# Vision tower of two layers on 8 cores: images in halves, constants split, attention's banks for the second expert stage, a token-major last sum, and new orders

## The chip, the cores and the metric

The kernel runs on all 8 cores of one Trainium2 chip. Each core works on 16 of the 128 images, with no exchange between cores. The time is that of the slowest core, in microseconds of the device. A core has five queues of instructions, each in program order, which wait for each other through semaphores: TensorE (PE in the profile, its weight loads shown as PEld), VectorE (DVE), ScalarE (ACT), GpSimd (POOL) and SyncE (SP), which here issues all transfers.

## The reference, cut

```python
def reference(x, ...):                                   # x: 128 images of 64 x 1000
    h = gelu(unfold(x, width=25, step=12) @ tok_weight + tok_bias)   # (128, 82 tokens, 64)
    h = h + attn0(layernorm(h), Wq, Wk, Wv, Wo)          # relu(causal logits) / row count
    h = h + moe0(layernorm(h), ...)                      # router MLP, best 2 of 6, three-layer experts
    h = h + attn1(layernorm(h), ...)                     # compressed q and kv, rope, causal softmax
    return h + moe1(layernorm(h), ...)                   # tokens + best 2 of 8, gelu experts

def moe1(tokens, router_w, w1, b1, w2, b2):
    rw, re = top_k(softmax(tokens @ router_w.T), 2); rw = rw / rw.sum(-1)
    combine = zeros((N, 8)).at[arange(N)[:, None], re].set(rw)
    out = tokens
    for e in range(8):
        out = out + combine[:, e:e+1] * (gelu(tokens @ w1[e] + b1[e]) @ w2[e] + b2[e])
    return out
```

## The kernel before, in words

The 16 images of a core are worked on in four quarters `c` of four images. An image gives 82 tokens of 64 numbers. In the feature-major form a tile has 128 rows (64 features of an even and of an odd image) and 164 columns (2 pairs of images x 82 tokens); in the token-major form it has 82 rows and 4 x 64 columns. The only transfers are the inputs and the four results.

For each quarter the stages are: 13 `taps` (the unfolding, as 26 matmuls that add up in one PSUM bank), `gelu` and `store` (token-major h); layer norm 0; the first attention (`ra_turn` to `ra_mix`, `ra_add`); layer norm 1; the first experts (`router`, `logits`, the routing on VectorE, `layer1`, `layer2`, then `turn_combine`, `copy_combine`, `spread`, `weigh`, `sum_bias`, `sum_pair`, `copy_sum`, `turn_sum`, `residual`); layer norm 2; the second attention (`sa_turn` to `sa_mix`, `sa_add`); layer norm 3; and the second experts, with the same functions and `i = 1`, but no `router` and no `layer2`.

In an expert stage the combine weights (82 tokens x experts, in several bf16 parts) are turned by `turn_combine` (L846) into PSUM, copied by ScalarE (`copy_combine`, L500), and spread over the hidden rows by a matmul with a selection matrix (`spread`, L864); VectorE multiplies them in (`weigh`, L1330). `sum_bias` opens the sum over experts and `sum_pair` (L876) adds a pair of experts. ScalarE copies the sum (`copy_sum`, L504), TensorE turns it to token-major (`turn_sum`, L883), and VectorE adds the residual (`residual`, L1337).

The order of work is written out by hand for each engine, as a list of such calls; a call waits on its semaphores, and holds up all that stand behind it on its engine. On VectorE the layer norms and routings are generators, and `go(norm[i][c], n)` runs `n` more steps of one.

The eight PSUM banks have fixed uses: banks 0 and 1 taps and hidden layers, 2 and 3 second layers and spreads, 4 the combine weights, the sum (columns 0 to 163) and the turned sum (columns 256 to 511) of both expert stages, 5 the expert inputs and logits, 6 and 7 the attentions. As bank 4 carries all three, `turn_combine` of a quarter waits until the residual of the quarter before has been added (L844).

Warming matmuls on a blank tile fill the time until data comes: `warm_up` (L672), `warm_until` (12 of them, paced by GpSimd's clearing of tiles, L337) and `keep_warm` (L677). The transfers are, in this order, `head0` and `head1` (tap weights and the first quarter's images, half each), `early` (identity, token bias, attention weights, mask), the images of the other three quarters with 1008 KB each, `moe0`, `late` and `moe1`. The first GpSimd cast (`round_constants`), the first `gelu` and the weight products (L690 to L696) wait for `early`; `turn_comp` (L703) waits for `late`.

ScalarE's functions are in table sets. A load of a set (ACT_TABLE_LOAD) stands in front of Exp after Gelu and of Gelu after Exp; Copy, Relu and Tanh need none of their own here.

## Time and profile before

| | us |
|---|---|
| median of three runs (lowest, highest) | 115.37 (114.45, 116.97) |
| the profiled execution | 114.9 |
| its span on the slowest core (core 1) | 112.9 |
| its span on the fastest core (core 0) | 109.9 |
| TensorE, VectorE, ScalarE, GpSimd busy on core 1 | 100.9, 75.9, 57.9, 35.9 |

All rows of the profile come from this one execution, from core 1 unless another core is named. "Busy" for TensorE includes time in its pipeline. The chain that ended last is followed back from the last instruction to what released each one. Line numbers are those of the kernel before.

### The profile page before, as it was taken

The numbers are of one execution on the slowest core, as the hardware profiler recorded it, in microseconds if no ns is written. First come the engines' busy times: TensorE is split into PE (matmuls) and PEld (weight loads), VectorE is DVE, ScalarE is ACT, GpSimd is POOL, SyncE is SP. The second block draws the span as 40 slices with busy tenths as digits, with TensorE's granted clock in tenths as the row PEclk, the third lists the DMA queues.
The fourth block names the chain that finished last, engine by engine and source line by source line (L and its number), as shares of the span: only waits on it lengthen the run. The fifth ranks groups of instructions, "written<-read, shape, count | busy, mean of one in ns | idle before, by whom it ended". The sixth has DMA issues, their size and how long they took to land.

```text
span 112.9 us, 2772 instructions; the slowest of 8 cores (109.9 to 112.9 us)
## 1 busy us (share of the span) xinstructions
PE 100.9 (89%) x936; PEld 86.0 (76%) x936; DVE 75.9 (67%) x424; ACT 57.9 (51%) x164; POOL 35.9 (32%) x77
## 2 busy tenths in 40 slices
PE   3949989999999999999999996999799998989930
PEld 3938777886798789898899895985788886858810
DVE  0000051294498999999889896599999899997610
ACT  5000141505288998486487375326858985242610
POOL 8970030037863303043021039816405005000000
PEclk9999999999999999999999999589999999999998
DMA  2989999991000000000000000000000000000100
GB/s 47 260 210 330 300 326 318 335 356 75 3 3 0 0 6 3 0 6 3 0 0 0 6 0 0 0 3 0 6 0 0 0 0 25 14 24 5 30 2 28
DMA packets 1645, 7.68 MB, mean 68 GB/s; under 512 B 152, under 2 KB 608, under 8 KB 1632
## 3 DMA queue, kind: packets, MB, share of 16 engines
q1 hardware_dynamic: 1632, 7.52, 21.5%
q8 instruction: 7, 0.11, 0.5%
q14 instruction: 6, 0.05, 0.1%
HBM read 7.18 MB, written 0.34 MB: 67 GB/s over the span
## 4 chain that ended last, share of the span: by engine, by line
PE 68%; DVE 11%; DMA 6%; ACT 5%; issue 3%; POOL 3%; DVEq 0%; ACTq 0%
PE bank L726 14%; PE bank L819 12%; PE bank L876 6%; DMA head<-head_dram 6%; PE bank L833 5%; PE bank L899 4%; POOL ln L384 3%; PE bank L864 3%; PE bank L767 3%; PE bank L741 2%; PE bank L774 2%; PE bank L906 2%; DVE h L1330 2%; DVE stats L1158 2%; PE bank L753 2%
## 5 line engine op out<-in xcount | busy, mean ns | idle before, releaser
L384 POOL TENSOR_TENSOR ln<-ln,power 82x4 f32<-82x4 f32 x16 | 17.5, 1095 | 52.7 <-DVE ln L1170 52.7
L819 PE MATMUL bank<-xt,moe_pack 128*128 128x164 f32 x112 | 21.3, 314 | 0.0
L1158 DVE BATCH_NORM_STATS2 stats<-h 82x6 f32<-82x64 f32 x64 | 9.6, 209 | 15.6 <-ACT h L462 15.3
L819 PEld LDWEIGHTS bank<-xt,moe_pack 128*128 128x128 f32 x112 | 16.3, 190 | 1.1 <-issue 0.5
L509 ACT ACTIVATE h<-bank,moe_pack 128x328 f32<-128x328 f32 x28 | 14.6, 529 | 4.7 <-PE bank L819 4.7
L1330 DVE TENSOR_TENSOR h<-bank,h 128x328 f32<-128x328 f32 x28 | 13.4, 493 | 1.9 <-PE bank L864 1.8
L726 PE MATMUL bank<-image,head 128*64 128x164 f32 x156 | 12.8, 307 | 0.0
L726 PEld LDWEIGHTS bank<-image,head 128*64 128x64 f32 x156 | 10.1, 136 | 1.1 <-issue 0.7
L876 PE MATMUL bank<-h,moe_pack 128*64 128x164 f32 x112 | 10.0, 312 | 0.0
L467 ACT ACTIVATE xt<-bank 128x164 f32<-128x164 f32 x16 | 4.8, 305 | 9.3 <-PE bank L741 9.2
L1178 DVE TENSOR_TENSOR xn<-xn,ln 82x256 f32<-82x256 f32 x16 | 7.2, 448 | 2.8 <-POOL ln L384 2.3
L833 PE MATMUL bank<-h,moe_pack 128*128 128x164 f32 x48 | 8.5, 310 | 0.0
L864 PE MATMUL bank<-m_ct,moe_pack 128*128 128x164 bf16 x56 | 7.7, 242 | 0.5 <-issue 0.4
L876 PEld LDWEIGHTS bank<-h,moe_pack 128*64 128x64 f32 x112 | 6.9, 136 | 1.4 <-issue 0.4
L458 ACT ACTIVATE patches<-bank,early 128x164 f32<-128x164 f32 x4 | 1.6, 397 | 11.4 <-PE bank L726 11.3
L514 ACT ACTIVATE h<-bank,moe_pack 128x328 f32<-128x328 f32 x12 | 6.3, 533 | 1.2 <-PE bank L833 1.1
L833 PEld LDWEIGHTS bank<-h,moe_pack 128*128 128x128 f32 x48 | 6.9, 190 | 0.0
L741 PE MATMUL bank<-early,xn 82*128 82x82 f32 x32 | 5.4, 250 | 1.4 <-DVE xn L1178 1.2
L1174 DVE TENSOR_TENSOR xn<-h,ln 82x256 f32<-82x256 f32 x16 | 6.5, 414 | 0.0
L504 ACT ACTIVATE summed_out<-bank 128x164 f32<-128x164 f32 x8 | 2.5, 307 | 7.9 <-PE bank L876 7.9
L741 PEld LDWEIGHTS bank<-early,xn 82*128 82x128 f32 x32 | 3.5, 141 | 3.2 <-issue 2.6
L672 PE MATMUL bank<-blank 128*128 128x128 bf16 x37 | 4.1, 313 | 1.9 <-POOL blank L323 1.9
(156 smaller groups left out, 212.1 us busy)
## 6 DMA issues: line engine op xcount, KB each, us to landing
image<-image_dram SPq DMA_DIRECT2D x3, 1008.0 KB, 14.4
moe_pack<-moe_dram SPq DMA_DIRECT2D x1, 987.0 KB, 19.2
moe_pack<-moe_dram SPq DMA_DIRECT2D x1, 975.5 KB, 20.9
head<-head_dram SPq DMA_DIRECT2D x1, 728.0 KB, 6.8
head<-head_dram SPq DMA_DIRECT2D x1, 696.0 KB, 8.5
late<-late_dram SPq DMA_DIRECT2D x1, 370.0 KB, 19.4
out_dram<-result SPq DMA_DIRECT2D x4, 82.0 KB
early<-early_dram SPq DMA_DIRECT2D x1, 233.5 KB, 9.5
```

What stands on the lines that cost most here:

```text
L384: pool.tensor_tensor(small_ln[i][c][:, 1, :], small_ln[i][c][:, 2, :], power[0:L, 0:1].broadcast_to([L, Q]), ALU.pow).then_inc(rooted[i], 1)
L509: act.activation(h1[c][k][:], both_images(hidden_bank(i, c * NE[i] + k)), (ACT.Relu, ACT.Gelu)[i], bias=W[i]["b1"][:, k:k + 1]).then_inc(h ...
L726: mm = pe.matmul(conv_bank[c][s * D:(s + 1) * D, 0:QCOLS], tap_weights(t), tap_image(c, i)[:, :, s, m:m + L], start=(t == 0), stop=(t == N ...
L741: mm = pe.transpose(dst[:, L * j:L * j + L], xn[i % 2][c][:, 2 * j:2 * j + 2, :].rearrange("p b d -> p (b d)"), ident[0:L, 0:L])
L819: mm = pe.matmul(both_images(hidden_bank(i, n))[:, s, :], W[i]["w1"][:, s, 2 * k:2 * k + 2, :].rearrange("p e h -> p (e h)"), xt[2 * i + 1 ...
L833: mm = pe.matmul(both_images(second_bank[n % 2])[:, s, :], W[0]["w2"][:, k, :], h1[c][k][:, s, :], start=True, stop=True)
L864: mm = pe.matmul(both_images(second_bank[n % 2])[:, s, :], sel[i][:, s, k, :], ct[i][c][:], start=True, stop=True)
L876: mm = pe.matmul(o_bank[s * D:(s + 1) * D, 0:QCOLS], W[i]["wo"][:, k, :], last_hidden[i][c][k][:, s, :], start=False, stop=(k == NE[i] - 1))
L1158: ins = dve.bn_stats(st[:, b, :], h[c][:, b, :])
L1174: n.mark(dve.tensor_tensor(xn[i % 2][c][:], h[c][:], mean.unsqueeze(2).broadcast_to([L, Q, D]), ALU.subtract))
L1178: dve.tensor_tensor(xn[i % 2][c][:], xn[i % 2][c][:], rstd.unsqueeze(2).broadcast_to([L, Q, D]), ALU.mult).then_inc(normed[i], 1)
L1330: dve.tensor_tensor(hidden[:], both_images(second_bank[n % 2]), hidden[:], ALU.mult).then_inc(hm_ready[i], 1)
```

## The change

- The images of quarters 1 to 3 come in two transfers each with a semaphore each, of three of six column groups; `taps` waits for the second half only at tap 7. The identity and the token bias become a pack `first` of their own, issued ahead of the first half of image 1; the rest of `early` follows that half.
- In the second expert stage the combine weights of quarters 1 to 3 are turned into bank 6, and the sums of quarters 1 and 3 are made in bank 7, both attention's. `turn_combine(1, c)` waits for the last attention values (c = 1) or for ScalarE's copy of the quarter before (c = 2, 3); `sum_bias(1, c)` waits for the last `sa_add` (c = 1) or for the residual of two quarters before.
- The sum of the last quarter, `TOKEN_MAJOR = ((1, 3),)`, is made token-major: the hidden tile is the stationary operand (82 columns for one image) and the expert weights are streamed, in 16 matmuls of 64 columns in place of 8 of 164. Its copy and its turning go, and the residual reads the sum's bank.
- On TensorE `keep_warm(5, 1)`, `keep_warm(2, 0)` and `keep_warm(1, 0)` go and a `keep_warm(1, 1)` comes; `warm_until` moves ahead of the first taps.
- The orders of GpSimd, ScalarE, TensorE and VectorE are written anew. On TensorE the taps come earlier, and `layer1(1, 0, ..)` and `layer1(1, 3, ..)` move ahead. On ScalarE Gelus of `hidden1(1, 0, ..)` now stand before `raise_(2)`, and `hidden1(1, 1, 0, 2)` between `raise_(2)` and `raise_(3)`. On VectorE the products of quarter 2 in the last stage stand behind most of the last routing.

Each order has 100 to 240 lines of calls. Shown are the start and the end of TensorE's, ScalarE's around the second attention, and the end of VectorE's.

```diff
+TOKEN_MAJOR = ((1, 3),)
...
-PACK_EARLY = [("ident", (128,)), ("tok_bias", (1,)), ("ra_raw", (4, D)), ("relu_mask", (L,))]
+PACK_FIRST = [("ident", (128,)), ("tok_bias", (1,))]
+PACK_EARLY = [("ra_raw", (4, D)), ("relu_mask", (L,))]
...
-        o_turned = o_bank[0:L, 256:512]
+
+        def combine_bank(i, c):
+
+            return sa_front if i and c else o_bank
+
+        def sum_bank(i, c):
+
+            return sa_back if i and c % 2 else o_bank
+
+        def turned_sum(i, c):
+
+            return sum_bank(i, c)[0:L, 256:512]
+
+        def token_major(i, c):
+
+            return (i, c) in TOKEN_MAJOR
         sa_front, sa_back = bank(6), bank(7)
...
-                def load_image(c):
-                    sp.dma_start(image[c - 1][:], A["image"][c - 1]).then_inc(image_loaded[c], 16)
+                def load_image(c, half):
+                    columns = slice(half * TAPS // 2, (half + 1) * TAPS // 2)
+                    sp.dma_start(image[c - 1][:, columns], A["image"][c - 1][:, columns]).then_inc(image_loaded[c][half], 16)
 
                 def load_moe(i):
                     sp.dma_start(moe_pack[i][:], A[f"moe{i}"]).then_inc(moe_loaded[i], 16)
 
                 for half in (0, 1):
                     sp.dma_start(head[half][:], A[f"head{half}"]).then_inc(head_loaded[half], 16)
+                sp.dma_start(first[:], A["first"]).then_inc(first_loaded, 16)
+                load_image(1, 0)
                 sp.dma_start(early[:], A["early"]).then_inc(early_loaded, 16)
-                load_image(1)
-                load_image(2)
-                load_image(3)
+                load_image(1, 1)
+                for c in (2, 3):
+                    load_image(c, 0)
+                    load_image(c, 1)
...
-                    pool.wait_ge(early_loaded, 16)
+                    pool.wait_ge(first_loaded, 16)
...
-                hidden1(0, 3, 2, 3)
-                raise_(1)
+                copy_p(1)
+                hidden1(1, 0, 0, 1)
+                copy_input(2, 2)
                 hidden2(3, 1, 2)
-                sa_copy_v(1)
-                copy_p(1)
-                copy_input(2, 2)
-                copy_input(3, 0)
                 copy_combine(0, 3)
                 hidden2(3, 2, 3)
+                hidden1(1, 0, 1, 2)
+                weight_of_second(1, 0)
                 copy_qk(2)
                 copy_sum(0, 3)
+                hidden1(1, 0, 2, 4)
+                copy_input(3, 1)
                 raise_(2)
-                copy_input(3, 1)
+                sa_copy_v(2)
                 copy_p(2)
-                sa_copy_v(2)
-                weight_of_second(1, 0)
-                hidden1(1, 0, 0, 1)
                 copy_input(2, 3)
-                hidden1(1, 0, 1, 4)
                 weight_of_second(1, 1)
+                hidden1(1, 1, 0, 2)
                 copy_qk(3)
                 copy_combine(1, 0)
                 raise_(3)
                 sa_copy_v(3)
                 copy_input(3, 2)
                 copy_p(3)
-                hidden1(1, 1, 0, 1)
+                hidden1(1, 1, 2, 4)
                 copy_sum(1, 0)
-                hidden1(1, 1, 1, 3)
                 copy_combine(1, 1)
-                hidden1(1, 1, 3, 4)
+                hidden1(1, 2, 0, 2)
...
-                        pe.wait_ge(image_loaded[c] if c else head_loaded[0], 16)
+                        pe.wait_ge(image_loaded[c][0] if c else head_loaded[0], 16)
...
-                        if c == 0 and t == HALF_TAPS:
-                            pe.wait_ge(head_loaded[1], 16)
+                        if t == HALF_TAPS:
+                            pe.wait_ge(image_loaded[c][1] if c else head_loaded[1], 16)
...
-                    wait(pe, added[2 * i + 1], c)
+                    if i == 0 or c == 0:
+                        wait(pe, added[2 * i + 1], c)
+                    elif c == 1:
+                        pe.wait_ge(sa_v_ready, NQ)
+                    else:
+                        pe.wait_ge(ct_ready[1], c)
                     for j in range(QPAIR):
-                        mm = pe.transpose(o_bank[:, j * L // 2:(j + 1) * L // 2].bitcast(BF16), cp[i][c][:, 2 * j:2 * j + 2, :].rearrange("p b c -> p (b c)"), ident16[0:L, 0:L])
+                        mm = pe.transpose(combine_bank(i, c)[:, j * L // 2:(j + 1) * L // 2].bitcast(BF16), cp[i][c][:, 2 * j:2 * j + 2, :].rearrange("p b c -> p (b c)"), ident16[0:L, 0:L])
                     mm.then_inc(ct_turned[i], 1)
...
                     pe.wait_ge(prepared[i], N_PREPARED[i])
+                    if i == 1 and c == 1:
+                        pe.wait_ge(added[2], NQ)
+                    elif i == 1 and c >= 2:
+                        pe.wait_ge(added[3], c - 1)
+                    bank_ = sum_bank(i, c)
                     for b in ((bo[0],) if i == 0 else (bo[1], bo_third)):
-                        pe.matmul(o_bank[:, 0:QCOLS], b[:], ct[i][c][:], start=(b is not bo_third), stop=False)
+                        if token_major(i, c):
+                            for j in range(QPAIR):
+                                pe.matmul(bank_[0:L, 128 * j:128 * j + 128], ct[i][c][:, j, :], b[:], start=(b is not bo_third and j == 0), stop=False)
+                        else:
+                            pe.matmul(bank_[:, 0:QCOLS], b[:], ct[i][c][:], start=(b is not bo_third), stop=False)
 
                 def sum_pair(i, c, k):
                     pe.wait_ge(hm_ready[i], c * NE[i] + k + 1)
-                    for s in (0, 1):
-                        mm = pe.matmul(o_bank[s * D:(s + 1) * D, 0:QCOLS], W[i]["wo"][:, k, :], last_hidden[i][c][k][:, s, :], start=False, stop=(k == NE[i] - 1))
-                    if k == NE[i] - 1:
+                    last = k == NE[i] - 1
+                    if token_major(i, c):
+                        for b in range(Q):
+                            j, s = divmod(b, 2)
+                            mm = pe.matmul(sum_bank(i, c)[0:L, D * b:D * b + D], last_hidden[i][c][k][:, s, L * j:L * j + L], W[i]["wo"][:, k, :], start=False, stop=(last and b == Q - 1))
+                    else:
+                        for s in (0, 1):
+                            mm = pe.matmul(sum_bank(i, c)[s * D:(s + 1) * D, 0:QCOLS], W[i]["wo"][:, k, :], last_hidden[i][c][k][:, s, :], start=False, stop=last)
+                    if last:
                         mm.then_inc(o_done[i], 1)
...
                 warm_up()
-                taps(0, 0, 4)
                 warm_until(2, 20, 26)
-                taps(0, 4, 13)
+                taps(0, 0, 13)
+                taps(1, 0, 3)
                 multiply_first()
                 turn_patches(0)
-                keep_warm(5, 1)
+                taps(1, 3, 13)
+                taps(2, 0, 2)
                 multiply_second()
-                taps(1, 0, 8)
                 ra_turn(0)
-                taps(1, 8, 11)
+                taps(2, 2, 5)
                 ra_query(0)
+                turn_patches(1)
                 ra_value(0)
-                taps(1, 11, 13)
...
+                turn_combine(1, 3)
+                sum_pair(1, 2, 0)
                 spread(1, 2, 3, 4)
-                sum_pair(1, 2, 0)
+                spread(1, 3, 0, 1)
                 sum_pair(1, 2, 1)
                 sum_pair(1, 2, 2)
                 sum_pair(1, 2, 3)
-                layer1(1, 3, 0, 1)
+                sum_bias(1, 3)
+                spread(1, 3, 1, 2)
+                sum_pair(1, 3, 0)
+                spread(1, 3, 2, 3)
                 turn_sum(1, 2)
-                layer1(1, 3, 1, 2)
-                turn_combine(1, 3)
-                layer1(1, 3, 2, 3)
-                spread(1, 3, 0, 2)
-                layer1(1, 3, 3, 4)
-                sum_bias(1, 3)
-                spread(1, 3, 2, 4)
-                sum_pair(1, 3, 0)
+                spread(1, 3, 3, 4)
                 sum_pair(1, 3, 1)
                 sum_pair(1, 3, 2)
                 sum_pair(1, 3, 3)
-                turn_sum(1, 3)
...
+                    if token_major(i, c):
+                        dve.wait_ge(o_done[i], c + 1)
+                        total = images(sum_bank(i, c))
+                    else:
+                        dve.wait_ge(sum_turned[i], c + 1)
+                        total = turned_sum(i, c).rearrange("p (b d) -> p b d", d=D)
                     dve.wait_ge(normed[2 * i + 1], c + 1)
                     if i == 1:
                         dve.wait_ge(both_ready, c + 1)
-                    dve.tensor_tensor((fin if i else h)[c][:], o_turned.rearrange("p (b d) -> p b d", d=D), (both if i else h)[c][:], ALU.add).then_inc(added[2 * i + 1], 1)
+                    dve.tensor_tensor((fin if i else h)[c][:], total, (both if i else h)[c][:], ALU.add).then_inc(added[2 * i + 1], 1)
 
...
+                go(routes[1][2], 1)
+                go(routes[1][3], 7)
+                weigh(1, 2, 0, 1)
+                go(routes[1][3], 2)
+                weigh(1, 2, 1, 3)
                 residual(1, 1)
-                go(routes[1][3], 5)
-                weigh(1, 2, 0, 4)
-                go(routes[1][3], 7)
+                weigh(1, 2, 3, 4)
+                weigh(1, 3, 0, 4)
                 residual(1, 2)
-                weigh(1, 3, 0, 4)
                 residual(1, 3)
```

## Rows read from the trace of the kernel before

**Rows 1.** Spans and granted clocks by core: core, us from first to last instruction, clock.

```profile
core 0: 109.9 us, clock 0.990
core 1: 112.9 us, clock 0.981
```

**Rows 2.** The page: busy time (share), then the chain that ended last, by engine.

```profile
PE 100.9 (89%) x936; PEld 86.0 (76%) x936; DVE 75.9 (67%) x424; ACT 57.9 (51%) x164; POOL 35.9 (32%) x77
...
PE 68%; DVE 11%; DMA 6%; ACT 5%; issue 3%; POOL 3%; DVEq 0%; ACTq 0%
```

**Rows 3.** Timeline of core 1, start: start us, us, engine, line, operation, count [idle].

```profile
2.13 2.43 SPq L301 DMA_DIRECT2D image<-image_dram  x3
...
5.40 0.76 SPq L313 DMA_DIRECT2D late<-late_dram  x1
...
6.35 1.30 POOL L337 MEMSET pace<- 128x256 f32 x5
...
7.58 1.33 PE L726 MATMUL bank<-head 128*64 128x164 f32 x16 [1.60 <-DMA head<-head_dram]
...
10.26 2.73 PE L726 MATMUL bank<-head 128*64 128x164 f32 x36
...
13.80 0.71 PE L677 MATMUL bank<-blank 128*128 128x256 bf16 x5
...
15.00 0.33 PE L696 MATMUL bank<-wo_t,early 64*64 64x64 f32 x4 [0.49 <-ACT wo_t L430]
```

**Rows 4.** The same timeline of core 0, TensorE: where its start stands.

```profile
13.06 0.33 PE L696 MATMUL bank<-wo_t,early 64*64 64x64 f32 x4 [0.49 <-ACT wo_t L430]
```

**Rows 5.** Instructions that touch the image tiles: us from issue to landing, three transfers.

```profile
DMA to landing us min/median/max: 12.1/14.4/16.8
```

**Rows 6.** The page, transfers: what, queue, count, KB each, us from issue to landing.

```profile
late<-late_dram SPq DMA_DIRECT2D x1, 370.0 KB, 19.4
```

**Rows 7.** Windows of core 1: stretch, length, busy by engine (instructions), PEclk, DMA share, GB/s.

```profile
13.00:14.00 1.00, 0.87 (x9) 0.65 (x10) 0.00 (x0) 0.40 (x1) 0.00 (x0) 1.00 0.98 339
...
23.00:24.00 1.00, 1.00 (x14) 0.92 (x14) 0.93 (x7) 0.00 (x0) 0.32 (x1) 1.00 0.96 348
```

**Rows 8.** The same windows of core 1, wider, where VectorE is fullest.

```profile
40.00:50.00 10.00, 9.84 (x98) 8.88 (x97) 9.44 (x64) 7.43 (x26) 1.96 (x2) 1.00 0.02 4
```

**Rows 9.** Windows of core 1, the gap at 69 us and the stretch behind it.

```profile
69.20:70.00 0.80, 0.15 (x2) 0.03 (x1) 0.65 (x1) 0.04 (x1) 0.80 (x2) 1.00 0.00 0
70.90:74.60 3.70, 3.70 (x21) 3.64 (x21) 2.58 (x11) 0.59 (x2) 2.50 (x7) 0.54 0.00 0
```

**Rows 10.** Timeline of core 0, TensorE: turning of the combine weights.

```profile
67.11 0.23 PE L846 MATMUL bank<-ident,m_cp 82*128 82x82 bf16 x2
```

**Rows 11.** Timeline of core 0, ScalarE: the copy of those combine weights.

```profile
68.97 0.32 ACT L500 ACTIVATE m_ct<-bank 128x164 bf16<-128x164 bf16 x1
```

**Rows 12.** Timeline of core 1, TensorE: the transposes of comp, from the late pack.

```profile
27.70 0.30 PE L703 MATMUL bank<-early,late 64*64 64x64 f32 x2
```

**Rows 13.** Chain that ended last, core 1: start us, us, what.

```profile
62.30 0.57 PE bank L938 x8
...
86.29 1.28 ACT L534
```

**Rows 14.** Timeline of core 1, the end.

```profile
103.17 0.19 DVE L1196 CAST m_cp<-m_left 82x64 bf16<-82x64 f32 x1
...
103.60 0.42 DVE L1337 TENSOR_TENSOR result<-bank,both 82x256 f32<-82x256 f32 x1 [0.24 <-PE bank L883]
...
104.17 0.23 PE L846 MATMUL bank<-ident,m_cp 82*128 82x82 bf16 x2
...
105.21 0.91 DVE L1330 TENSOR_TENSOR h<-bank,h 128x328 f32<-128x328 f32 x2 [1.19 <-PE bank L864]
...
106.42 1.41 PE L876 MATMUL bank<-h,moe_pack 128*64 128x164 f32 x16
...
108.69 0.42 DVE L1337 TENSOR_TENSOR result<-bank,both 82x256 f32<-82x256 f32 x1 [1.41 <-PE bank L883]
```

560 lines of the change are left out of this document (282 added, 278 removed).

## The prediction

> **What bounds the kernel now.** I read the list of cores first, since the time is that of the slowest. Core 1 spans 112.9 us and core 0 109.9 us, with a mean clock of 0.981 against 0.990 [rows 1]. The profiled execution took 114.9 us, 2.0 us more than that span and 0.4% under the median of 115.37 us; my sum is made against 114.9. Then the page: TensorE is busy for 89% of the span, VectorE 67%, ScalarE 51%, and 68% of the chain that ended last is TensorE's [rows 2]. But VectorE is at 9.44 of 10 us from 40 to 50 us [rows 8], so in the body neither engine can run far ahead of the other. The gains to look for are at places where TensorE's queue, which is in program order, waits. The timelines of the two ends and the windows show four.
>
> (1) The start. Core 1 begins its first taps at 7.58 us, breaks off for twelve warming matmuls, takes up the other nine taps at 10.26 us, and ends the weight products only at 15.00 + 0.33 us, with five more warming matmuls at 13.80 us and 0.49 us of idle before the last product [rows 3]. Core 0 has the same product at 13.06 us [rows 4]: half of the distance between the cores is in the start.
> (2) On core 0 the combine weights of quarter 3 are turned at 67.11 + 0.23 us, and copied only at 68.97 us [rows 10, 11]: 1.6 us in which ScalarE's queue stands at two input copies whose transposes wait for VectorE.
> (3) On core 1 TensorE is busy 0.15 of 0.80 us at 69.2 us, and from 70.9 us it has a granted clock of 0.54 for 3.7 us, its 1.2 GHz level for most of it, although it is then busy all the time [rows 9].
> (4) The end. The routing of quarter 3 is done at 103.17 + 0.19 us, but the turning of its weights starts at 104.17 us, because it shares a bank with the sum that `residual(1, 2)` reads from 103.60 to 104.02 us. From the first product (105.21 us) to the last residual (108.69 us) it is 3.48 us, with a copy and a transpose in it [rows 14].
>
> **The change part by part.**
> *Start.* The twelve warming matmuls now stand before all taps. The last tile is cleared at 6.35 + 1.30 = 7.65 us [rows 3]; with two warming matmuls behind it the taps start at about 7.9 us. Nine taps took 2.73 us [rows 3], so 13 take 3.9 us and end at 11.8 us, where they ended at 13.0 us. Next come three taps on the first half of image 1. The whole image landed at 2.13 + 12.1 = 14.2 us [rows 3, 5]. At 339 GB/s [rows 7] its second half (516 kB) is 1.5 us of that and the rest of the early pack (173 kB), which now follows, 0.5 us, so the first half is there at about 12.2 us. The weight products and the transposes of quarter 0 are some 0.9 us; taps are not counted, as they only change places. That gives 12.2 + 0.9 = 13.1 us where core 1 stood at 15.3: a gain of 2.2 us. Core 0, whose images come earlier, gains 0.7 us (11.8 + 0.9 against 13.4). The five warming matmuls go for nothing: taps fill the wait for the weight copies. Bounds: 0 and 2.2 us; I take 2.2, since TensorE sets the pace until about 30 us.
>
> *Transfers.* Three issues become six and one becomes two, all on SP's queue, whose issues end at 5.40 us plus two, far ahead of the data. The cost of a split transfer lies between nothing and the time of the whole one over again: images landed 12.1 to 16.8 us after issues at 2.13 to 3.9 us, 3.2 us apart [rows 3, 5], so at most 3 x 3.2 = 9.7 us in all. The nearest row for shorter pieces is the late pack with 2.9 KB for each partition: as it passed, at 23 us, the rate was 348 GB/s, and 339 GB/s under the image's 8 KB [rows 7]. I take nothing. The Trainium skill (DMA: Bandwidth & Descriptors, Anatomy of one DMA) gives a transfer some 2.0 us plus bytes over 436 GB/s, and its section Bandwidth advises 1 MiB or more in each. By that, six halves cost 19.1 us and three wholes 13.1 us, 6.0 us more. The windows speak against paying it in series, as other transfers are in flight all the time.
>
> *Orders, layer 0 and attention.* In front of the gap at 69 us `layer1(1, 0, ..)` is now interleaved, where before TensorE waited for `sa_turn(2)`; `copy_combine(0, 3)` no longer waits behind `copy_input(3, 0)`. The most this can give is the 1.6 us of [rows 10, 11]; the least is nothing, if VectorE, which must deliver there too, is late by as much. I take 0.5. With the gap filled I expect the slow stretch to go. 3.7 us at 0.54 are at most 1.7 us lost; a part of it fell on time that was waited anyway, so I take 1.3.
>
> *ScalarE's tables.* Gelu now comes before `raise_(2)` and again between `raise_(2)` and `raise_(3)`, so that Gelu and Exp change places five times in the second half instead of three: two more loads of 1.28 us. One of those of before is in the chain [rows 13]. Loads that start while ScalarE would wait for VectorE's maximum are hidden. Between 0 and 2.6 us I take 0.6, half of one, as only the load before `raise_(2)` stands in an attention chain that had none. The Trainium skill (ScalarE: Activation LUTs, What ACT_TABLE_LOAD costs) counts a drain too, 2.66 us for each change of set; half of one would then be 1.3 and the sum 110.9 us. The chain's row ends after 1.28 us.
>
> *Banks of the second expert stage.* `turn_combine(1, 3)` no longer waits for `residual(1, 2)`: 104.17 - 103.36 = 0.8 us. What it now waits for, ScalarE's copy of quarter 2's weights, is long done. VectorE takes three products of quarter 2 and `residual(1, 1)` behind the last routing, 3 x 0.46 + 0.42 = 1.8 us; about 1.0 us of it lies under the turning and copying (104.17 to 105.21), and the routing ends earlier by the three products that stood in it. Between 0.8 lost and 0.6 won I take nothing.
>
> *Last sum token-major.* Sixteen matmuls with 82-column weights replace eight in pairs. The nearest row is the attention's mixing, four such in 0.57 us [rows 13]; a pair sum took 1.41 / 4 = 0.35 us [rows 14]. The copy and the transposes go. The fourth spread can follow the second product, 1.2 us after the first began; three groups of 0.57 behind it end at 2.9 us, where the residual started at 3.48: 0.5 us won, between 0.3 (if all four groups queue behind the last spread) and 0.9.
>
> Sum for core 1: 114.9 - 2.2 - 0.5 - 1.3 + 0.6 - 0.8 - 0.5 = 110.2 us. The fast core comes close to it without the slow stretch (109.9 + 2.0 - 0.7 - 0.5 + 0.6 - 1.3 = 110.0 us), so which core is last hardly matters.
>
> **The rivals.**
> *Lost inside.* The start's 2.2 us are eaten before 60 us, since VectorE has no room [rows 8] and reads its new order with waits at other places; the middle gives nothing. The time is then 110.2 + 2.2 + 0.5 = 112.9 us. For it: 9.44 of 10 us busy. Against it: VectorE waits while TensorE works in the first 20 us, so it moves ahead too.
> *The clock falls all the same.* Seven warming matmuls fewer, and another gap of 0.8 us in the new order: 110.2 + 1.3 = 111.5 us. For it: one such gap did it on core 1 [rows 9]. Against it: TensorE waited 1.60 us at 6 us without any such effect [rows 3].
> *The transfers get slower.* The late pack landed at 5.40 + 19.4 = 24.8 us [rows 3, 6]; its first reader on TensorE ran at 27.70 us [rows 12] and now comes at 27.7 - 2.2 + 0.9 (three taps of image 3 go before it) = 26.4 us. With the full 9.7 us the pack lands at 34.5 us and TensorE stands for 8.1 us: 118.3 us. It decides from the point where the pack comes 4.7 us after it is wanted, at 31.1 us, or 1.05 us more for each half image. Against it: the equal rates of [rows 7]. Its chance is 0.08. By the fixed cost of the page of the Trainium skill named above (6.0 us more) the pack would land at 30.8 us and the time would be 114.6 us.
>
> **How the numbers follow.** Forecast 0.55, lost inside 0.22, clock 0.15, transfers 0.08. With all best ends (start 2.2, copy 1.6, clock 1.7, tables 0, bank 1.4, sum 0.9) it would be 107.1 us, with half of what these add beyond the forecast 108.7; I set the low end at 108.0. The high end is the lost-inside case with both table loads bare, 112.9 + 2.0 = 114.9, taken as 114.8. Faster by over 2% means under 112.6 us; about 2% is what a measurement of this kernel can tell from no change. Forecast (0.50 of its 0.55), clock (0.13) and a third of lost inside (0.07) make 0.70; slower is the last rival, 0.08; the rest is 0.22.
>
> **What would show it.** In the profile after: all taps of quarter 0 in one piece, ending near 11.8 us, and the second weight product followed by taps 2 us earlier than before; no wait of `turn_comp` for a transfer; a granted clock of 1.00 through 60 to 80 us on all cores; five table loads behind the first experts in place of three, with the one before `raise_(2)` ahead of its maximum; the last turning of weights within 0.1 us of the last routing step, and the last residual some 2.9 us after the first product of quarter 3. It is wrong if VectorE has new waits of over 1 us between 30 and 60 us, or if the spans of the cores still differ by 3 us.

## The result, and the profile after

The changed kernel takes 123.56 us (median of 4 executions, 123.32 to 123.88), the kernel before 116.17 us (4 executions beside them, 114.45 to 117.57). The ratio is 1.077, 95% interval 1.057 to 1.096: slower, outside the range and on the side that I gave 0.08. The profiled execution took 123.32 us. First the cores, as in [rows 1] (us from first to last instruction, mean granted TensorE clock):

```profile
core 0: 120.8 us, clock 0.831
...
core 4: 120.6 us, clock 0.824
core 5: 120.7 us, clock 0.828
core 6: 108.4 us, clock 0.998
core 7: 107.4 us, clock 0.998
```

This is the whole result in a few rows; cores 1 to 3 stand like core 0, at 120.3 to 121.2 us. Six cores are 10 us slower than the mean core before, at a clock of 0.83; two are faster than any core before, where the span was 109.9 to 112.9 us. The eight run the same program. In five executions the cores fell in pairs of neighbours (0 and 1, 2 and 3, 4 and 5, 6 and 7): 15 of 20 pairs at 0.82 to 0.83 and 119.9 to 121.8 us, the other five at 0.98 or more and 107.4 to 108.9 us. Which pairs are spared changes from one execution to the next, but in each at least two pairs fell, so the slowest core always had the low clock.

The page of the slowest core, to be held against [rows 2], [rows 5] and [rows 6] (busy time; granted clock in 40 slices; chain by engine; two transfers, with us from issue to landing):

```profile
PE 111.3 (92%) x945; PEld 97.9 (81%) x945; DVE 76.6 (63%) x424; ACT 60.4 (50%) x165; POOL 35.0 (29%) x77
...
PEclk9999888888888888888888888888888888888887
...
PE 81%; DMA 8%; ACT 3%; issue 1%; SPq 1%; DVE 1%; DVEq 0%
...
image<-image_dram SPq DMA_DIRECT2D x6, 504.0 KB, 12.9
...
late<-late_dram SPq DMA_DIRECT2D x1, 370.0 KB, 18.5
```

VectorE works as long as before (76.6 us against 75.9), TensorE 10.4 us longer with nine more matmuls, and the clock row shows why: it drops in the fifth slice, at 12 us, and never comes back. The timeline and windows of core 0 show the place (windows: stretch, length, busy by engine, PEclk, DMA share, GB/s):

```profile
6.49 2.14 PE L702 MATMUL bank<-blank 128*128 128x256 bf16 x12 [0.51 <-POOL sa_v L357]
8.56 3.84 PE L751 MATMUL bank<-head 128*64 128x164 f32 x52
12.23 1.12 PE L751 MATMUL bank<-image,head 128*64 128x164 f32 x12
...
8.00:12.00 4.00, 4.00 (x56) 3.75 (x56) 0.00 (x0) 0.00 (x0) 0.00 (x0) 1.00 0.98 280
12.00:13.00 1.00, 1.00 (x16) 0.99 (x14) 0.00 (x0) 0.40 (x1) 0.00 (x0) 0.91 1.06 327
...
14.00:60.00 46.00, 45.73 (x387) 39.67 (x387) 30.59 (x175) 24.41 (x71) 14.07 (x23) 0.81 0.26 87
```

The twelve warming matmuls and the 13 taps (L751) of quarter 0 stand in one piece, as forecast, from 6.49 to 12.40 us; on this core the first three taps of quarter 1 (twelve records) follow without a gap. At about 12.4 us the granted clock goes from 1.00 to 0.81, between the levels of 1.2 GHz (0.50) and 2.4 GHz (1.00), and stays there through matmuls, transfers and waits alike. Core 6, with the same instructions, keeps its clock:

```profile
8.02 3.84 PE L751 MATMUL bank<-head 128*64 128x164 f32 x52
12.23 1.06 PE L751 MATMUL bank<-image,head 128*64 128x164 f32 x12 [0.37 <-DMA image<-image_dram]
...
14.00:60.00 46.00, 45.34 (x446) 39.90 (x446) 35.88 (x212) 29.11 (x88) 14.99 (x24) 1.00 0.28 93
```

In the same 46 us core 6 runs 446 matmuls and core 0 387. Behind 12.4 us a fallen core takes 120.8 - 12.4 = 108.4 us, a spared one 108.2 - 12.4 = 95.8: 13% more, at a clock that makes matmuls 1 / 0.81 = 1.23 times as long. TensorE's clock sets a good half of that time.

Two things are to be explained: the fall, and the 2.4 us that the change gains where the clock holds (the median of the ten spared cores is 108.2 us, that of all eight before 110.65).

### The profile page after: what moved, and what is told of

Read it like the earlier page. It is cut to its first block, busy times and chain, and to the rows that moved or that the text cites. A ratio compares the mean times of both kernels' runs of the same rounds, so it can differ in the third digit from the quotient of the medians.

```text
span 121.2 us, 2793 instructions; the slowest of 8 cores (107.4 to 121.2 us)
## 1 busy us (share of the span) xinstructions
PE 111.3 (92%) x945; PEld 97.9 (81%) x945; DVE 76.6 (63%) x424; ACT 60.4 (50%) x165; POOL 35.0 (29%) x77
## 4 chain that ended last, share of the span: by engine, by line
PE 81%; DMA 8%; ACT 3%; issue 1%; SPq 1%; DVE 1%; DVEq 0%
PE bank L844 16%; PE bank L751 12%; DMA image<-image_dram 8%; PE bank L921 8%; PE bank L858 7%; PE bank L894 4%; PE bank L944 4%; PE bank L951 3%; PE bank L799 3%; PE bank L792 3%; PE bank L766 2%; PE bank L983 2%; PE bank L918 2%; PE bank L785 2%; PE bank L970 2%; PE bank L928 1%
## 5 line engine op out<-in xcount | busy, mean ns | idle before, releaser
L844 PE MATMUL bank<-xt,moe_pack 128*128 128x164 f32 x112 | 24.8, 354 | 0.0
L844 PEld LDWEIGHTS bank<-xt,moe_pack 128*128 128x128 f32 x112 | 19.5, 222 | 0.9 <-issue 0.8
L534 ACT ACTIVATE h<-bank,moe_pack 128x328 f32<-128x328 f32 x28 | 14.4, 530 | 3.2 <-PE bank L844 3.1
L751 PE MATMUL bank<-image,head 128*64 128x164 f32 x156 | 15.2, 348 | 0.6 <-DMA image<-image_dram 0.6
L751 PEld LDWEIGHTS bank<-image,head 128*64 128x64 f32 x156 | 11.8, 155 | 2.4 <-issue 1.1
L858 PE MATMUL bank<-h,moe_pack 128*128 128x164 f32 x48 | 10.7, 358 | 0.0
L483 ACT ACTIVATE patches<-bank,first 128x164 f32<-128x164 f32 x4 | 1.6, 397 | 17.3 <-PE bank L751 17.3
L921 PE MATMUL bank<-h,moe_pack 128*64 128x164 f32 x96 | 9.9, 350 | 0.0
L858 PEld LDWEIGHTS bank<-h,moe_pack 128*128 128x128 f32 x48 | 8.3, 222 | 0.4 <-issue 0.3
L921 PEld LDWEIGHTS bank<-h,moe_pack 128*64 128x64 f32 x96 | 6.9, 153 | 1.6 <-issue 0.9
L894 PEld LDWEIGHTS bank<-m_ct,moe_pack 128*128 128x128 bf16 x56 | 5.3, 108 | 1.1 <-DVE h L1373 0.3
L766 PE MATMUL bank<-first,xn 82*128 82x82 f32 x32 | 5.7, 264 | 0.1
L766 PEld LDWEIGHTS bank<-first,xn 82*128 82x128 f32 x32 | 4.3, 154 | 1.0 <-DVE h L1229 0.6
## 6 DMA issues: line engine op xcount, KB each, us to landing
image<-image_dram SPq DMA_DIRECT2D x6, 504.0 KB, 12.9
```

Source lines behind the costliest of these rows:

```text
L534: act.activation(h1[c][k][:], both_images(hidden_bank(i, c * NE[i] + k)), (ACT.Relu, ACT.Gelu)[i], bias=W[i]["b1"][:, k:k + 1]).then_inc(h ...
L751: mm = pe.matmul(conv_bank[c][s * D:(s + 1) * D, 0:QCOLS], tap_weights(t), tap_image(c, i)[:, :, s, m:m + L], start=(t == 0), stop=(t == N ...
L766: mm = pe.transpose(dst[:, L * j:L * j + L], xn[i % 2][c][:, 2 * j:2 * j + 2, :].rearrange("p b d -> p (b d)"), ident[0:L, 0:L])
L844: mm = pe.matmul(both_images(hidden_bank(i, n))[:, s, :], W[i]["w1"][:, s, 2 * k:2 * k + 2, :].rearrange("p e h -> p (e h)"), xt[2 * i + 1 ...
L858: mm = pe.matmul(both_images(second_bank[n % 2])[:, s, :], W[0]["w2"][:, k, :], h1[c][k][:, s, :], start=True, stop=True)
L894: mm = pe.matmul(both_images(second_bank[n % 2])[:, s, :], sel[i][:, s, k, :], ct[i][c][:], start=True, stop=True)
```

## The experiments on the fall

The first theory, U in the expectations: the warming matmuls and the taps as one unbroken piece bring the clock down (W, where the warming is held to be needed too). Theory D there blames the denser work behind the first quarter. Its rivals in the first job were the orders behind the start and the split transfers. Each edit below is to the changed kernel unless the text says otherwise.

**e1**, the taps of quarter 0 broken as before:

```diff
+taps(0, 0, 4)
 warm_until(2, 20, 26)
-taps(0, 0, 13)
+taps(0, 4, 13)
```

> The changed kernel, but the twelve warming matmuls stand behind the fourth tap again, as before the change; all else is the changed kernel. Theory U (the unbroken piece): in the changed kernel the granted clock fell to 0.81 at 12.3 to 12.6 us on six cores, behind twelve warming matmuls and 13 taps of 3.84 us without a break. With the taps broken in two the clock should stay at 1.00 on all cores and the time be 109 to 112 us. Theory D (density after the first quarter): what counts is that taps of images 1 and 2 now follow at once; then the clock falls here too, at about 13 us, and the time is 122 to 125 us.

Measured: 111.77 us (111.45 to 111.86); ratio to before 0.981 (0.976 to 0.986). No pair of 16 falls. One line moved is worth 11.8 us.

**e2**, TensorE's whole start in the order of before (`multiply_first`, `turn_patches(0)`, `keep_warm(5, 1)` and `multiply_second` ahead of the taps of quarter 1):

> The changed kernel with TensorE's start as before: four taps, the warming matmuls, nine taps, weight products with five warming matmuls and a wait between them, and only then the taps of image 1. Theories U and D both expect a clock of 1.00 and 111 to 113 us, as the start's gain is given back. If the clock falls here, the cause is not in TensorE's first 15 us.

Measured: 113.60 us (112.28 to 115.04); ratio 0.992 (0.987 to 0.997). No pair falls. The taps and products in the new order are worth 113.6 - 111.8 = 1.8 us.

**e3**, the kernel before with that one move and nothing else:

```diff
-taps(0, 0, 4)
 warm_until(2, 20, 26)
-taps(0, 4, 13)
+taps(0, 0, 13)
```

> The kernel before, with one edit: the warming matmuls stand ahead of all 13 taps, as in the change. Theory U: the clock falls to 0.81 at about 12.5 us on several cores, and the time is 123 to 127 us, over 7% more than before. Theory D: the clock stays, since the gap between the weight products is still there, and the time is within 2% of before (114 to 116 us).

Measured: 125.11 us (124.9 to 125.74); ratio 1.098 (1.091 to 1.104). 15 of 16 pairs fall. Core 0, timeline and windows:

```profile
8.34 3.84 PE L726 MATMUL bank<-head 128*64 128x164 f32 x52
...
14.00:60.00 46.00, 45.57 (x394) 39.33 (x396) 29.82 (x177) 23.59 (x67) 13.98 (x21) 0.81 0.26 86
```

No new bank, order or transfer of the change is needed for the fall; the move does it alone.

**e4**, the kernel before with the split transfers and the pack `first` alone:

> The kernel before with the change's transfers alone: images in halves, the identity and the token bias in a pack of their own. My sum took this at nothing: 114 to 116 us, late pack landed within 1 us of before. The rival of slower transfers: the pack lands several us later and TensorE waits at the transposes of comp. If the transfers are what brings the clock down, it falls here.

Measured: 115.72 us (115.26 to 116.3); ratio 1.015 (1.003 to 1.026). No pair falls. The transfers are not the cause of the fall. By themselves they gain nothing in the old order, where no taps of a half image stand ahead of the products; the interval lies above 1, so they seem to cost 0.3 to 2.6% there, where my sum had nothing.

The next job asked what about the start does it. **f1** breaks the taps at the same tap as e1, but with zeros, so that all cores start at once at 8.02 us. **f2** leaves the piece whole and starts it when the second half of the head has landed, at another time on each core. **f3** leaves the warming out. **f4** makes the break short.

```diff
 warm_until(2, 20, 26)              # f3: pe.wait_ge(tiles_cleared, 25) in its place
+pe.wait_ge(head_loaded[1], 16)     # f2 only
-taps(0, 0, 13)
+taps(0, 0, 4)                      # f4: 7
+keep_warm(12, 3)                   # f4: 4
+taps(0, 4, 13)                     # f4: 7
```

> The changed kernel with twelve warming matmuls more, between the fourth and the fifth tap (taps 0 to 3, twelve warming matmuls on a blank tile, taps 4 to 12). GpSimd's clearing still lets the first tap of all cores start at 8.0 us at once. Theory U (the unbroken piece of 13 taps): the clock stays at 1.00 on all cores and the time is 111 to 113 us, 1.3 us over the run with the warming matmuls moved. Rival S (the common start): the clock falls because the cores, which before the change started as their data landed, 5.6 to 7.6 us, now all start at 8.02 us; then it falls here too, at about 12.5 us, and the time is 122 to 126 us.

> The changed kernel, but the first tap waits for the second head pack as well, so that the 13 taps start as that transfer lands on each core (8.5 to 10 us by the runs so far) and run without a break. Theory U: the clock falls some 4.4 us after each core's first tap, and the time is 122 to 126 us. Rival S: it stays, or falls on cores that start together only, and the time is 111 to 114 us.

> The changed kernel without the twelve warming matmuls; the first tap waits for the same clearing of tiles, so it starts at 7.7 us behind an idle stretch of 1.6 us. If the 13 taps alone do it (theory U as it stands), the clock falls again, at 12.1 us, 122 to 126 us. If what counts is the warming matmuls and the taps as one piece (theory W), it stays at 1.00, unless the idle stretch brings the 1.2 GHz level for a while: 109 to 113 us.

> The changed kernel with four warming matmuls on a blank tile (0.45 us) between taps 6 and 7 of quarter 0. Theory U in its strong form, any break in the taps: the clock stays, 110 to 112 us. If the break must be longer or earlier, it falls on some or all pairs of cores, 122 to 126 us.

Measured: f1 111.43 us (111.29 to 111.64), ratio 0.969 (0.957 to 0.981), no pair; f2 123.94 us (123.48 to 126.94), 9 of 16 pairs; f3 112.20 us (112.12 to 123.7), ratio 0.975 (0.958 to 0.992), 2 of 16 pairs, both in one execution; f4 111.26 us (110.73 to 112.38), ratio 0.969 (0.950 to 0.987), no pair. A common start of the cores is not the cause (f1 has it, f2 not). f3 shows that the fall can come without the warming. How much the warming adds f3 can't tell, since its idle stretch slowed the taps as well: in its kept execution they last 3.84 us on three cores and 5.1 to 6.8 us on the other five (core 0: 5.52 us, with a granted clock of 0.50 from 8.2 to 11.4 us). And f4's break is only this (core 5, timeline of TensorE):

```profile
8.02 2.17 PE L751 MATMUL bank<-head 128*64 128x164 f32 x28
10.12 0.61 PE L702 MATMUL bank<-blank 128*128 128x256 bf16 x4
10.66 1.89 PE L751 MATMUL bank<-head 128*64 128x164 f32 x24
```

TensorE is busy throughout, and the clock holds. So it can't be how busy the engine is alone. The four matmuls differ from taps in their type (bf16), their shape and in that they multiply zeros. The last of these makes theory P: what counts is an unbroken stretch of work on real data. **z1** leaves the instructions and their order as they are and lets the taps of quarter 0 read a cleared tile, so it leaves out quarter 0's images; **h2** does so for the first seven taps alone.

```diff
-mm = pe.matmul(..., tap_weights(t), tap_image(c, i)[:, :, s, m:m + L],
+mm = pe.matmul(..., *((pace[:, 0, 0:D], pace[:, 1, 0:QCOLS]) if c == 0
+                      else (tap_weights(t), tap_image(c, i)[:, :, s, m:m + L])),
```

> The changed kernel as it is, but the 26 matmuls of quarter 0's taps read a cleared tile for weights and image, of the same shapes and types; quarter 0's images are left out of the computation by it. The instructions and their times are the same. If the fall of the clock hangs on how busy TensorE is, it falls to 0.81 at 12.3 to 12.6 us as in the changed kernel: 123 to 125 us. If it hangs on what the array has to compute (theory P, a limit on what the arrays draw), it stays at 1.00: 109 to 112 us.

> The changed kernel with its order as it is (12 warming matmuls, then all 13 taps unbroken), but taps 0 to 6 of quarter 0 multiply a cleared tile, so a part of quarter 0's images is left out; taps 7 to 12 read the real data. Theory P by dose (1.9 us of real data unbroken in place of 3.84 us are too little): no fall, clock 0.99 or above, 111.0 to 112.2 us. Rival E (the clock falls by what the engine reads at about 10.4 to 12 us, whatever stood before): the granted clock falls to 0.81 behind 12 us on most cores, 122 to 124 us.

Measured: z1 111.60 us (111.01 to 112.15), ratio 0.960 (0.954 to 0.968); h2 111.28 us (110.73 to 111.75), ratio 0.966 (0.960 to 0.972). No pair of 16 falls in either. Core 0 of z1:

```profile
8.02 3.84 PE L751 MATMUL bank<-pace 128*64 128x164 f32 x52
```

The same type, shape and 3.84 us in the same place, and no fall. The granted clock answered to what the taps read. The likely reason is the numbers that are multiplied; z1 reads them from another tile too, which no run separates. The piece on real data was not run again beside z1 and h2. Where it was run (the changed kernel, e3, f2) it fell in 39 of 52 pairs.

If so, a break of matmuls on real data should be none. **h3** put four in place of f4's zeros, writing one half of the output rows; **h4** four pairs, one matmul for each half, as the taps are; **h5** moved f4's zeros from tap 7 back to tap 10; **h1** is a longer break of zeros at tap 7.

```diff
 taps(0, 0, 7)                      # h5: 10
-keep_warm(4, 3)                    # h1: 12, h5: 4
+for t in range(4):                 # h4; h3 has s = 0 and t = 0 only
+    for s in (0, 1):
+        pe.matmul(bank(3)[s * D:(s + 1) * D, 0:QCOLS], tap_weights(t),
+                  tap_image(0, TAP[t][0])[:, :, s, TAP[t][1]:TAP[t][1] + L], ...)
 taps(0, 7, 13)                     # h5: 10
```

> f4_short_break with its four matmuls on zeros between taps 6 and 7 replaced by four tap matmuls on real data (quarter 0's image and weights, into a bank whose content is not used), about 0.6 us as the four on zeros were. The taps end as late as there. Theory P (real data unbroken, not the place of the taps in time): the granted clock falls to 0.81 behind 12 us on at least four cores, 122 to 124 us, as with no break. Rival T (the break helps since the second half of the taps comes later, at 10.66 in place of 10.2 us, or since another bank is written between): clock 1.00, 111 to 112 us.

> As h3_break_with_data, but the break between taps 6 and 7 is four pairs of matmuls on quarter 0's images, one for each half of the array's output columns, as the taps themselves are (h3's four wrote one half only and took 0.14 us each of its eight records, where the taps' records take 0.077 us). So about 1.2 us, like h3's, with nothing in it that differs from a tap but the bank written: real data in both halves from 8.02 us to about 13.1 us. Theory P2 (an unbroken stretch with both halves of the array on real data): the granted clock falls to 0.81 on at least four cores, 122 to 124 us. Rival T (the timing of what follows the 13 taps, or the change of bank, decides; the stretch on data does not): clock 1.00, 111 to 112 us as in h3.

> f4_short_break with the four matmuls on zeros behind tap 9 in place of tap 6: a first piece of about 3.0 us of taps in place of 2.17, a second of 0.9. Theory P2 (length of the stretch with both halves on real data decides, somewhere between 2.2 and 3.84 us): no more than one execution of four near 123 us if 3.0 us are short enough, else all near 123. Rival T (any break gives the same): 111 to 112 us in every execution.

> The changed kernel with twelve warming matmuls on zeros between taps 6 and 7 of quarter 0 (4 in f4_short_break, whose base fell once in one of eight executions when the last sum was changed). Theory P (a long unbroken stretch of matmuls on real data, right behind the warming piece, brings the granted clock down to 0.81; zeros in between break it): 111.3 to 112.0 us in every execution, clock 0.99 or above on all cores, the late taps ending about 0.8 us later than with the break of four, hidden up to the first half of image 1. Rival R (the fall comes by chance, once in some ten executions, whatever the length of the break): one execution near 123 us in about half of the sets of this size.

Measured: h3 111.30 us (111.15 to 112.16), ratio 0.968 (0.961 to 0.976), no pair of 16. Theory P as I had put it for h3 fell with that. h4 124.19 us (123.8 to 124.37), 18 of 24 pairs; h5 123.57 us (123.3 to 123.73), 9 of 20 pairs, at least one in each execution; both beside a before of 115.40 us. h1 111.53 us (111.33 to 112.37), ratio 0.969 (0.964 to 0.974), no pair of 24. The breaks of h3 (core 0), h4 (core 3) and h5 (core 0):

```profile
10.02 1.14 PE L991 MATMUL bank<-head 128*64 128x164 f32 x7
...
10.99 0.30 PE L991 MATMUL bank<-head 128*64 128x164 f32 x1
```

```profile
8.02 2.17 PE L751 MATMUL bank<-head 128*64 128x164 f32 x28
10.02 1.28 PE L992 MATMUL bank<-head 128*64 128x164 f32 x16
11.13 1.96 PE L751 MATMUL bank<-head 128*64 128x164 f32 x24
...
12.00:13.00 1.00, 1.00 (x16) 0.98 (x14) 0.00 (x0) 0.00 (x0) 0.00 (x0) 0.87 0.82 239
```

```profile
8.31 3.00 PE L751 MATMUL bank<-head 128*64 128x164 f32 x40
11.25 0.61 PE L702 MATMUL bank<-blank 128*128 128x256 bf16 x4
11.79 1.09 PE L751 MATMUL bank<-head 128*64 128x164 f32 x12
```

h3's eight records take 1.27 us, 0.16 each; h4's sixteen 1.28 us, 0.08 each, as the taps' 28 in 2.17 us. The two matmuls of a pair run at the same time, each in its half of the output. In h3's break only one half of the output was written, in h4's both, and both breaks last alike. With pairs on real data from 8.02 us on the clock falls, at about 12.3 us on core 3 of h4; with one half resting for some 1.1 us it doesn't. So the later second piece and the other bank, rival T of h3 and h4, are out, and "any break gives the same", rival T of h5, too. Two limits remain. h3 repeats one tap's matmul four times while h4 takes four different ones, which was not told apart from the resting half. And h1, h2 and h3 ran on one chip, on which nothing fell in any run and the unbroken piece was not tried; h4 and h5 ran on another.

All runs, by the share of pairs of cores that fell (both under a mean clock of 0.92). The pieces are unbroken pairs of tap matmuls on real data in the kept executions, in us; a piece counts the three taps of quarter 1 where they follow without a gap, which adds 0.9.

| pieces on real data at the start | runs | pairs fallen |
|---|---|---|
| 6.0 | h4 | 18 of 24 |
| 3.8, or up to 4.8 with quarter 1; warming ahead | after, e3, f2 | 39 of 52 |
| 3.8, on five cores slowed; no warming ahead | f3 | 2 of 16 |
| 3.0, four on zeros, 1.9 to 2.2 | h5 | 9 of 20 |
| 1.3, twelve on zeros, 3.6 | e1, f1 | 0 of 32 |
| 2.2, four on zeros, 1.9 to 2.8 | f4, g1, g2, g3 | 1 of 88 |
| 2.2, twelve on zeros, 2.7 | h1 | 0 of 24 |
| 2.2, four that write one half, then the rest | h3 | 0 of 16 |
| 1.3, twelve on zeros, 2.7 | before, e2, e4 | 2 of 260 |
| 1.8 to 2.7, zeros ahead | h2 | 0 of 16 |
| 1.0, the three taps of quarter 1 | z1 | 0 of 16 |

The length of the longest piece alone does not order the runs. f1 has 3.56 us in one piece, more than h5's 3.0, and no pair of it or of e1 falls; but their break is longer, twelve matmuls against h5's four, and comes earlier (f1, core 0):

```profile
10.70 2.73 PE L751 MATMUL bank<-head 128*64 128x164 f32 x36
13.26 1.00 PE L751 MATMUL bank<-image,head 128*64 128x164 f32 x12
```

f4 and h5 have the same thirteen taps and the same four matmuls on zeros; moving these from tap 7 to tap 10 takes the fall from no pair of 16 to 9 of 20 (on two chips). What the runs support is theory P with a place: pairs on real data, unbroken from the first tap on, bring the fall, and a break after 4 or 7 taps mostly prevents it. A rule for other places they don't give.

The kernel before has nine taps in 2.73 us behind its zeros [rows 3]. Two of its 204 pairs fell, both in one execution, which took 125.34 us. And the kept execution of h4 has a fallen pair with the low clock ahead of any tap (shown at the end), so not every fall counted here is the taps' doing.

## The experiments on the rest

The base of these is f4, whose clock holds, so that sizes of a microsecond can be read. f4 ran earlier and on another chip; the kernel before took 115.90 us beside it and 116.13 us beside g1 to g3, so less than half a microsecond can't be read.

**g1**, the last sum feature-major again, with its copy and turning (`TOKEN_MAJOR = ()`, `copy_sum(1, 3)`, `turn_sum(1, 3)`):

> The kernel with the short break (four warming matmuls between taps 6 and 7), with the last sum feature-major again, its copy and its turning back. My prediction gave the token-major sum 0.5 us (0.3 to 0.9): the median core's span 108.3 us would become 108.8 us. If the slower matmuls eat it, there is no difference.

Measured: 112.07 us (110.49 to 123.04); one pair of 16 fell, in the execution of 123.04 us. The other three are 110.49, 111.00 and 113.15 us against f4's 110.73 to 112.38: no difference that these runs can show.

**g2**, two more table loads ahead of `raise_(2)`:

```diff
 hidden1(1, 0, 2, 4)
+act.activation(spare[:, 0:1], blank[:, 0:1], ACT.Exp)
+act.activation(spare[:, 1:2], blank[:, 0:1], ACT.Gelu)
 copy_input(3, 1)
```

> The kernel with the short break, with two more table loads of ScalarE (a one-column Exp and a one-column Gelu) in front of raise_(2), 2.6 us and two short activations. If the loads there stand in the chain, as I took for half a load, the span grows by 1.3 to 2.9 us (109.6 to 111.2 us on the median core). If they are hidden under waits for VectorE, it grows by less than 0.5 us.

Measured: 117.59 us (116.94 to 119.11), 6.3 us over f4. Core 3, ScalarE's timeline, then windows:

```profile
74.56 1.28 ACT L662 ACT_TABLE_LOAD   x1
...
76.06 1.28 ACT L663 ACT_TABLE_LOAD   x1
...
77.78 1.28 ACT L560 ACT_TABLE_LOAD   x1
...
74.00:78.00 4.00, 1.13 (x10) 0.88 (x9) 1.60 (x9) 3.92 (x7) 1.27 (x4) 0.97 0.00 0
78.00:82.00 4.00, 4.00 (x20) 3.85 (x21) 3.04 (x21) 2.74 (x7) 1.00 (x1) 0.50 0.02 4
```

The loads with their two short activations last 2.8 us and stand bare: TensorE is busy for 1.13 of 4 us, and behind that gap it has the 1.2 GHz level (0.50) until about 91 us. This is the stretch of [rows 9] again, and it costs more than the loads that made the gap. I had expected 1.3 to 2.9 us or under 0.5, without a price for the clock.

**g3**, images 1 to 3 in one transfer each, the rest of f4 kept:

> The kernel with the short break, with the three images in one transfer each, behind first and early. By my sum the first taps of image 1 then wait for the whole image, 1.5 us and a little more longer, and the median core's span goes from 108.3 to about 109.8 us. If the split costs bandwidth (the run of the kernel before with the split alone was 1.45% slower) it is the other way round: 107.5 to 108 us.

Measured: 114.88 us (114.69 to 116.52), ratio to before 0.987 (0.980 to 0.993), 3.6 us over f4. Core 3, TensorE:

```profile
15.42 1.91 PE L749 MATMUL bank<-image,head 128*64 128x164 f32 x12 [2.86 <-DMA image<-image_dram]
```

TensorE waits 2.86 us for the whole of image 1, and then does twelve records in 1.91 us where f4 takes 1.00. I had expected 1.5 us; the slow records show that TensorE has the 1.2 GHz level behind its wait, which I had not priced. The new order needs the halves. But e4 shows that they give nothing without it.

## Why the prediction was wrong, point by point

**The step that failed** is the first of the start: "The twelve warming matmuls now stand before all taps", which I costed as a matter of time only (taps from 7.9 to 11.8 us). The time was right: on core 6 the taps run from 8.02 to 11.86 us. What I left out is what the piece does to the clock. The price is 120.8 - 108.2 = 12.6 us on a fallen core; e1 takes it away (111.77 us) and e3 brings it into the kernel before (125.11 us). My rival *The clock falls all the same* had the opposite sign, a gap that is idle and costs 1.3 us; here the clock fell where TensorE was full. It was to be asked because the change joined two pieces of full work that had been apart: no row of before shows 13 taps unbroken right behind warming matmuls, so "nothing" needed a price from the other side as well.

That state of the clock is told of by a page that my prediction did not draw on. The Trainium skill (TensorE: Matmul & The Clock Gate, Part 1: The HAM clock gate) has a third state besides the two: a limiter of the peak current that takes a whole die to 13/16 of 2.4 GHz (0.8125) once three of its cores run dense matmuls, and that operands of zeros don't trip. The rows agree on the height, 0.81, and on the data, 123.56 us against z1's 111.60. They differ on the reach. In the profiled execution above cores 4 and 5 fell and 6 and 7, of the same die, did not; in one of h5 cores 2 and 3 were the only ones that fell. And by the rule alone a kernel as dense as the one before, TensorE 89% busy on core 1 [rows 2] and 90% on the others, would fall too; 2 of its 204 pairs did. As a rival in the prediction it would have been worked out so: the stretch from 12 us on, 98 us at 0.81, with the 68% of the chain that is TensorE's [rows 2] longer by 0.23: some 15 us more than 110.2, against 13.4 measured.

**What held, read on the cores whose clock holds.** The forecast of 110.2 us is a span of 108.2 with the 2.0 us around it; the spared cores have 107.4 to 108.9, and f4 takes 111.26 us, e1 111.77.
- *Start.* 2.2 us forecast, 1.8 us by e2 against e1. The first half of image 1 is used from 12.23 us on core 6 (12.2 forecast).
- *Transfers.* A half lands 12.9 us after issue where a whole took 14.4, as the median. But the late pack is issued at 8.52 us on core 6, not at the 5.40 us that I had kept for it, since there are more issues ahead of it on SP's queue and each takes its time. It lands 17.9 us later, at 26.4 us, and its reader runs at 27.40 us. The rival *The transfers get slower* lived on that margin: 1.0 us where I had 1.6 (24.8 against 26.4). The rule of the Trainium skill cited there (DMA: Bandwidth & Descriptors, Bandwidth) would have had the images whole; g3 has them so and is 3.6 us slower. That section's figures and the 2.0 us for each transfer were measured there with transfers that GpSimd issues; here SyncE issues.
- *Middle.* The clock stays at 1.00 where [rows 9] has 0.54, and TensorE has no gap from 60 to 70 us. Core 6:

```profile
66.00:70.00 4.00, 4.00 (x39) 3.86 (x38) 3.90 (x30) 3.97 (x9) 1.12 (x1) 1.00 0.00 0
70.00:75.00 5.00, 4.90 (x43) 3.90 (x41) 4.26 (x19) 3.01 (x11) 2.75 (x6) 1.00 0.01 2
```

- *Tables.* Five loads for three, as forecast. The one before `raise_(2)` does not come ahead of its maximum; it stands right behind the last copy, and the Exp right behind it (core 6, ScalarE):

```profile
74.96 1.28 ACT L559 ACT_TABLE_LOAD   x1
76.26 0.98 ACT L559 ACTIVATE sa_prob<-bank,sa_soft 82x82 f32<-82x82 f32 x4
```

  What two loads more cost there is shown by g2, 6.3 us with the clock. What the change's own two cost was not measured by taking them away, so my 0.6 us is neither confirmed nor refuted.
- *End.* The weights of quarter 3 are turned within 0.1 us of the last routing step, as forecast, and 0.8 us are won. Then they are lost again (core 6; the last cast of the routing ends at 97.66 + 0.19 us):

```profile
97.96 0.23 PE L876 MATMUL bank<-ident,m_cp 82*128 82x82 bf16 x2
...
98.55 0.56 PE L894 MATMUL bank<-m_ct,moe_pack 128*128 128x164 bf16 x4
99.05 1.05 PE L921 MATMUL bank<-h,moe_pack 128*64 128x164 f32 x12
...
100.29 0.30 PE L894 MATMUL bank<-m_ct,moe_pack 128*128 128x164 bf16 x2
```

```profile
98.92 0.89 DVE L1373 TENSOR_TENSOR h<-bank,h 128x328 f32<-128x328 f32 x2
100.63 0.50 DVE L1373 TENSOR_TENSOR h<-bank,h 128x328 f32<-128x328 f32 x1 [0.82 <-PE bank L894]
...
103.45 0.42 DVE L1385 TENSOR_TENSOR result<-bank,both 82x256 f32<-82x256 f32 x1 [0.87 <-PE bank L918]
```

  From the end of the routing to that of the last residual it is 103.87 - 97.85 = 6.0 us, against 109.11 - 103.36 = 5.75 before [rows 14]. The two records at 98.92 us are quarter 2's last product and quarter 3's first, which starts at about 99.3 us. The sums of quarter 2 (twelve records of L921) and the biases stand in TensorE's queue ahead of quarter 3's second spread, so VectorE waits 0.82 us between its first and second product of quarter 3. First product to last residual was forecast at 2.9 us and is 4.1, against 3.48 before [rows 14]. My "Between 0.8 lost and 0.6 won I take nothing" looked only at VectorE's queue; the loss sat in TensorE's. That the token-major sum is worth 0.5 us is not borne out either: g1 shows no difference. Its low bound of 0.3 was wrong in itself: by the prediction's own terms, four groups behind the last spread end at 1.2 + 4 x 0.57 = 3.48 us, where the residual started before, so nothing is won.

So with the clock held the time is 111.3 to 111.8 us, 1.1 to 1.6 us over the 110.2 forecast. The end alone would account for it (0.8 + 0.5 won by my sum, 0.3 lost by the rows); the start is another 0.4. Since the middle's terms (0.5, 1.3 and 0.6 us) were not measured one by one, that the rest comes out even is in part luck.

**The version to keep.** h1 (111.53 us, six executions within 1.04 us, no pair of 24) beats both kernels, 3.1% under the one before. f4 has the lower median, 111.26 us, but g1, which has its start, fell once.

## What to carry over

When a change joins two full pieces of matmuls that had been apart, read the granted clock of every core behind the joint before anything else; a fall there outweighs all the waits that the change removes, and on one core it is enough. Break a long dense piece early with something light (here four matmuls on zeros at tap 7 held the clock, at tap 10 they did not always), and measure many executions, since the fall comes by pairs of cores and by chance. An instruction that stops waiting gives nothing if the queue of the engine that feeds the next one is in another order: follow the last products through every queue, not only the one that was blocked.

## What was unexpected of the chip

- A mean granted clock of 0.81 for over 100 us with TensorE full. It depends on what the taps read: 123.56 us with images, 111.60 us with a tile of zeros, the same instructions.
- It comes by pairs of neighbouring cores, and not always with the load. In h4's profiled execution cores 0 and 1 had it from about 5 and 7 us on, ahead of any tap (8.2 and 8.5 us), and lost it at 57 us, with 1.00 from there to the end (core 0):

```profile
6.00:7.00 1.00, 0.53 (x5) 0.30 (x5) 0.00 (x0) 0.00 (x0) 1.00 (x9) 0.81 1.00 188
...
55.00:57.00 2.00, 2.00 (x14) 1.97 (x14) 1.97 (x18) 0.81 (x3) 0.00 (x0) 0.81 0.00 0
57.00:58.00 1.00, 1.00 (x9) 1.00 (x8) 0.34 (x4) 0.87 (x3) 0.81 (x1) 0.98 0.00 0
```

- A gap behind the piece does not always help: core 2 of the changed kernel was idle for 0.56 us ahead of the fall at 12.5 us. Nor did a gap of 0.20 us inside it, on core 5:

```profile
8.03 2.17 PE L751 MATMUL bank<-head 128*64 128x164 f32 x28
10.40 1.89 PE L751 MATMUL bank<-head 128*64 128x164 f32 x24 [0.20 <-DMA head<-head_dram]
```

- Open: why later pieces as long, 3.56 us of taps on real data from 14.11 us on core 2 of f4, bring no fall; why the 3.56 us of f1 don't while a first piece of 3.0 us in h5 often does; what the two cores of a pair share; and what ends the low clock. None of this was tried further.
